# Value products of the L1 attention: two blocks of eight heads in place of four blocks of four

## The diff under test

`weigh` takes a half of the heads (eight, two groups of four) in place of one group. It is called after unit 9 for the first half and after unit 1 of the next sequence for the second; the calls after units 5 and 13 are gone. The exponentials have sixteen buffers in place of eight, and ScalarE waits for the buffers to come free at units 0 and 8 alone. The products themselves, their number and their order within a group of heads stay.

```diff
-    PB = 8
+    PB = H
...
-            def weigh(t, par, g):
-
-                pe.wait_ge(s["exp_done"], t * H + HG * (g + 1))
-                if g == 0:
+            def weigh(t, par, half):
+
+                pe.wait_ge(s["exp_done"], t * H + HH * (half + 1))
+                if half == 0:
                     pe.wait_ge(s["va_ready"], t + 1)
-                    after(pe, s["av_ready"], 2 * t)
-                if g == 2:
-                    pe.wait_ge(s["av_ready"], 2 * t + 1)
-                for kt in range(R):
-                    for i in range(HG):
-                        unit = g * HG + i // 2 * 2 + kt
-                        m = pe.matmul(pav[ROWS * i:ROWS * (i + 1), g % 2, :], va[par][:, kt, g * HG + i, :],
-                                      probs[unit % PB][:, i % 2, :], start=(kt == 0), stop=(kt == R - 1))
-                        if kt == R - 1:
-                            m.then_inc(s["av_done"], 1)
+                after(pe, s["av_ready"], 2 * t + half)
+                for g in (2 * half, 2 * half + 1):
+                    for kt in range(R):
+                        for i in range(HG):
+                            m = pe.matmul(pav[ROWS * i:ROWS * (i + 1), g % 2, :], va[par][:, kt, g * HG + i, :],
+                                          probs[g * HG + i // 2 * 2 + kt][:, i % 2, :], start=(kt == 0), stop=(kt == R - 1))
+                            if kt == R - 1:
+                                m.then_inc(s["av_done"], 1)
...
-                        weigh(t - 1, 1 - par, NG - 1)
+                        weigh(t - 1, 1 - par, 1)
...
-                    if cur and b in (HG + 1, 2 * HG + 1, 3 * HG + 1):
-                        weigh(t, par, b // HG - 1)
+                    if cur and b == HH + 1:
+                        weigh(t, par, 0)
...
-                        after(act, s["av_done"], t * H + HG * (b // HG - 1))
+                        if b % HH == 0:
+                            after(act, s["av_done"], (t - 1) * H + HH * (b // HH + 1))
                         act.activation(probs[b % PB][:], p2[b % 2][:], ACT.Exp, scale=SM).then_inc(s["exp_done"], 1)
```

## The program it belongs to

```python
q = (src @ q_w).reshape(b, s, h, hd).transpose(0, 2, 1, 3)      # k and v likewise
scores = jnp.einsum('bhqd,bhkd->bhqk', q, k) / np.float32(np.sqrt(hd))
scale = jax.nn.sigmoid(jnp.einsum('bhsd,hd->bhs', q, scale_w)) * 2.0
scores = scores * scale[..., None]
aw = jax.nn.softmax(scores, axis=-1)
out = jnp.einsum('bhqk,bhkd->bhqd', aw, v).transpose(0, 2, 1, 3).reshape(b, s, d)
gate = jax.nn.sigmoid(out @ gate_w + gate_b)
attn = out * gate @ out_w
x = _ln(src + attn, n1_g, n1_b)
```

## The kernel as it stood

| what | before |
|---|---|
| median of 3 runs | 3852.84 us (3851.68 to 3858.32) |
| profiled execution | 3853.45 us, its span 3851.5 us |
| share busy: PE, DVE, ACT | 83%, 71%, 46% |
| first call of the attention, first to last maxima product | 1507.7 to 2114.0 us |
| 1720 to 1910 us (190 us inside that call): PE, PEld, DVE, ACT busy | 188.57, 137.60, 150.47, 134.50 us |
| granted TensorE clock there | 1.00 |

### One profiled run, no edit

One profiled execution on the slowest core, in us unless ns is written; L12 is line 12 of the kernel. 1 busy time (PEld: TensorE's weight loads), 2 busy tenths in 40 slices (PEclk: granted clock), 3 DMA queues, 4 the chain that ended last, 5 costly groups with the idle time before them and its releaser, 6 DMA issues. The chain is left out here.

```text
span 3851.5 us, 65668 instructions
## 1 busy us (share of the span) xinstructions
PE 3183.1 (83%) x18091; PEld 2248.2 (58%) x18091; DVE 2751.5 (71%) x7513; ACT 1768.4 (46%) x3749; POOL 471.4 (12%) x616
## 2 busy tenths in 40 slices
PE   4999999879999996999999649146579999974870
PEld 3666666456666664777777526134357777754550
DVE  5777777666777776777777626779967777756557
ACT  2333333344333332777777426311147777762452
POOL 0000000000000001000000344100010000006340
PEclk8999999899999998999999569678789999985885
DMA  4333333003333331100000112100011000011212
GB/s 126 114 109 115 110 112 110 2 0 117 114 110 114 108 117 45 22 21 21 21 21 20 47 56 61 56 3 0 0 24 22 21 21 21 21 33 46 63 60 71
DMA packets 190340, 219.43 MB, mean 57 GB/s; under 512 B 36395, under 2 KB 115955, under 8 KB 190195
## 3 DMA queue, kind: packets, MB, share of 16 engines
q1 hardware_dynamic: 174754, 196.15, 17.6%
q0 software_dynamic: 13312, 20.25, 1.5%
q10 hardware_dynamic: 2128, 1.37, 0.2%
HBM read 165.40 MB, written 26.00 MB: 50 GB/s over the span
## 5 line engine op out<-in xcount | busy, mean ns | idle before, releaser
L452 ACT ACTIVATE silu_f<-pg_f 128x512 f32<-128x512 f32 x512 | 306.4, 598 | 727.1 <-PE pg_f L387 726.6
L478 DVE TENSOR_TENSOR gated_f<-silu_f,pu_f 128x512 f32<-128x512 f32 x512 | 350.6, 685 | 278.3 <-PE pu_f L387 197.9
L436 PE MATMUL po_f<-hid_f,wd 128*128 128x512 f32 x1024 | 523.8, 593 | 0.9 <-DVE hid_f L486 0.7
L1275 DVE TENSOR_REDUCE nmax_g1a<-p_g1a 128x2 f32<-128x512 f32 x512 | 343.6, 687 | 85.9 <-PE p_g1a L1063 81.5
L1275 DVE TENSOR_REDUCE nmax_g2a<-p_g2a 128x2 f32<-128x512 f32 x512 | 343.5, 687 | 85.6 <-PE p_g2a L1063 81.0
L486 DVE TENSOR_TENSOR hid_f<-gated_f,wide_f 128x512 f32<-128x512 f32 x512 | 354.6, 693 | 42.3 <-DVE biased_f L535 7.7
L385 PE MATMUL pg_f<-xTh_f,wgh 128*128 128x512 f32 x512 | 367.9, 719 | 0.0
L1204 ACT ACTIVATE probs_g2a<-p_g2a 128x512 f32<-128x512 f32 x512 | 292.5, 598 | 129.6 <-PE p_g2a L1053 125.7
L1204 ACT ACTIVATE probs_g1a<-p_g1a 128x512 f32<-128x512 f32 x512 | 292.3, 598 | 128.2 <-PE p_g1a L1053 124.3
L1053 PE MATMUL p_g2a<-qD_g2a,kT_g2a 128*128 128x512 f32 x512 | 242.5, 475 | 6.1 <-ACT probs_g2a L1204 1.1
L1053 PE MATMUL p_g1a<-qD_g1a,kT_g1a 128*128 128x512 f32 x512 | 242.6, 475 | 5.7 <-ACT probs_g1a L1204 1.4
(11 more groups left out here) (527 smaller groups left out, 6678.3 us busy)
## 6 DMA issues: line engine op xcount, KB each, us to landing
wide_f<-wrow_f SPq DMA_DIRECT2D x1024, 128.0 KB, 2.9
qD_g1a<-qT_g1a SPq DMA_DIRECT2D x256, 48.0 KB
qD_g2a<-qT_g2a SPq DMA_DIRECT2D x256, 48.0 KB
xb_g1e<-moe_sorted SPq DMA_DIRECT2D x72, 66.0 KB, 1.8
xb_g2e<-moe_sorted SPq DMA_DIRECT2D x72, 66.0 KB, 1.8
yg_g1e<-moe_result SPq DMA_DIRECT2D x8, 512.0 KB, 4.0
yg_g2e<-moe_result SPq DMA_DIRECT2D x8, 512.0 KB, 4.1
out_dram<-X SPq DMA_DIRECT2D x1, 4096.0 KB, 15.9
```

Source lines behind the costliest of these rows:

```text
L436: pe.matmul(po[:], K.wd[:, p, :], hid[p % HB][:], start=(p == 0), stop=(p == pairs - 1)).then_inc(s["down_done"], 1)
L452: act.activation(silu[p % 2][:], pg[p % 2][:], ACT.Silu).then_inc(s["silu_done"], 1)
L478: v.tensor_tensor(gated[p % 2][:], silu[p % 2][:], pu[p % 2][:], ALU.mult).then_inc(s["gated_done"], 1)
L1275: v.tensor_reduce(nmax[:, :, h], p1[h % 2][:], AX.X, ALU.max, negate=True).then_inc(s["nmax_done"], 1)
```

## Timing with the edit

New time over old: 1.0016, so close to no change.

The median went from 3856.12 us to 3862.2 us (17 runs of each); the ratio is 1.0016, with a 95% interval of 1.0010 to 1.0023. The kernel became slower by 6 us, inside the forecast range, but by a quarter of the 25 us that were forecast. The range, 3830 to 3910 us, also holds the time before, so that the result lies in it says little.

A forecast was written before the change was run, and what follows sets the result against it. Three engines in lockstep, VectorE's 687 ns reductions filling most of L1's attention, were taken to bound it. Waits of 1.84 - 1.43 = +0.41 us a sequence, times 64, gave 26 us: 3879 us; predicted 3878 us, range 3830 to 3910.

The forecast's parts named there:

- two places that lose and two that gain: VectorE in L1's attention: waits vanish without the blocks at units 13 and 5; longer blocks at units 1 and 9 add waits.
- A block of thirty-two pieces: Value products on TensorE: one 1.00 us block plus four more fours, 0.23 us apart, holds TensorE for 1.92 us.
- Joining two blocks: TensorE's value products in L1's attention: each joint saves TensorE only 0.08 us, and perhaps as much at the entry.
- the sum of VectorE's waits: Per sequence in L1's attention: 1.84 us of waiting added less 1.43 us given back, +0.41 us.
- the second term: VectorE's waits given back per sequence: 0.92 us at unit 13, 0.30 and 0.21 us at unit 5, 1.43 us in all.
- the 0.92 us put on each long block: Units 1 and 9: longer blocks come with both maxima buffers drained, each adding 0.92 us of VectorE's waiting.
- The strongest way to the other side: L1's attention: VectorE and ScalarE catch up during long blocks, TensorE is short; 20 us saved, 3832 us; chance of faster 0.29.

## Looking back

### Why the prediction had the direction and the mechanism right and the size wrong

The main cause: joining the blocks takes 0.54 us of each sequence of 19.15 us off TensorE, and all of it and a little more comes back as waits of TensorE soon after the places where a block was taken away, for VectorE and ScalarE, which are not ready there when TensorE comes sooner. A sequence is worked off in sixteen units, and a unit's time runs from its score product to the next one. In the traces the units 5 and 13, which lost their blocks, became 1.09 and 1.18 us shorter; the units 1 and 9, whose blocks doubled, 0.87 us longer each; that is -0.54 us. The units 8 and 0 grew by 0.33 and 0.14 us, waiting for VectorE's maxima, and the units 6 and 7 by 0.16 us together, unit 6 by waiting for an exponential; unit 14 shrank by 0.02 us. The net is +0.07 us a sequence, some 5 us for the 64 sequences of both calls, of the 6 us measured.

That these waits belong to the blocks taken away, and not to the long ones, was shown: with only the block at unit 5 moved into unit 9, the units 6 to 8 grew as in the whole change, though VectorE's gaps up to unit 5 were those of the kernel before; with only the block at unit 13 moved into unit 1, unit 0 grew and the units 6 to 8 stayed. That VectorE is behind the units 8 and 0 was shown too: with its reductions cut from 687 to 423 ns in both kernels, the added time there vanished but for 0.03 us, and the long blocks made the kernel 25 us faster in place of 6 us slower. That unit 6 waits for ScalarE rests on the trace; no run relieved ScalarE.

- That the long blocks would move VectorE's idle time, with two places that lose and two that gain, and that this outweighs what TensorE saves: right. Joining only the first half (unit 5 into unit 9) made the kernel 0.45% slower, joining only the second half (unit 13 into unit 1) made it 0.29% faster, and together they give the 0.16% of the change. With the sixteen buffers alone, and the blocks left short, nothing moved (ratio 0.9997).
- A block of thirty-two pieces was put at 1.92 us; it took 1.86 us. The fours start 0.216 us apart and not 0.23, which had been drawn from a product's modelled duration of 0.38 us. Joining two blocks was to save TensorE 0.08 us, and perhaps as much at the entry. It saved 0.14 us, and with the entry 0.23 us (units 5 and 9) and 0.31 us (units 13 and 1), in place of 0.16 us.
- The step that failed is the sum of VectorE's waits, 1.84 us added less 1.43 us given back, and in it above all the second term. It was read off as the idle times in the rows, 0.92 + 0.30 + 0.21 us; it measured 1.72 us. When an operation of VectorE no longer waits, it starts 84 ns before the recorded end of the one ahead of it, and is itself recorded some 12 ns shorter (681 in place of 693 ns for a reduction). So each wait that vanishes gives back about 0.1 us more than its idle time: three waits, 0.29 us, the whole error of this term.
- The added waits were 1.79 us: 0.84 and 0.86 us for the 0.92 us put on each long block, and 0.09 us at the cast of the queries at unit 8, which was not forecast. So the net was 0.07 us a sequence where 0.41 us was forecast. A small difference of two large terms was carried to the total as if it were as sure as they are. That the sign still came out right was partly luck: the errors of the terms, 0.29 and 0.05 us, took away all but 0.07 us of it.
- The strongest way to the other side was TensorE being short, 20 us faster. Its premise was half true. Before the change VectorE's reductions held TensorE hardly at all, since cutting them in that kernel gained only 0.12% (interval 0.01% to 0.23%); whether ScalarE did was not tested. But once 0.54 us a sequence was taken off TensorE, VectorE and ScalarE were the late ones.

### What to carry to other kernels

When work of one engine is gathered into fewer, longer blocks, count the waits of the other engines place by place. Lengthening a block costs its whole added length where its consumers have nothing left to work on: VectorE waited 0.84 and 0.86 us more behind blocks that had grown by 0.86 us. Taking a block away gives back only what its consumers had waited for it: 1.02 us at unit 13, but 0.70 us at unit 5, where VectorE had work of its own on keys and queries. Join only the pairs whose removed block starves the others by more than the lengthened block adds: here unit 13 into unit 1 alone gained 0.29%, and unit 5 into unit 9 lost 0.45%. Where a forecast is the difference of two sums of over a microsecond, an error of 0.1 us in each wait decides it, so the range has to come from the terms and not from the net.

### What the runs showed of the hardware

Two operations of VectorE back to back overlap: the second starts 84 ns before the recorded end of the first (in the changed kernel 1807.94 + 0.29 us against 1808.15 us), so a wait costs more than the idle time that the profile puts beside it. The Trainium skill, VectorE: DVE Perf Modes, "The DRAIN you can't avoid", says that an operation does not start before the pipeline has emptied, and that one which is not held starts earlier; the 84 ns here fit the second.

Four products of 32 columns each run side by side: sixteen pieces hold TensorE for 1.00 us and thirty-two for 1.86 us, 0.216 us for each four at a granted clock of 1.00. The Trainium skill, TensorE: Matmul & The Clock Gate, "Why this matters for your kernels", says that products whose outputs lie in distinct column groups run concurrently; the trace agrees, with the four starting within 0.02 us of each other and the next four 0.216 us later.
